# Slot owners computed in two passes, and the second feed-forward's expert weights loaded and split during the output projection

### What does this kernel compute?

```python
def _L0_ffn_ref(hidden_states, gate_w, w_gate, w_up, w_down):     # E, F, TOP_K = 8, 176, 2
    logits = x @ gate_w.T
    probs = softmax(logits); top_w, sel = top_k(probs, TOP_K)
    top_w = top_w / sum(top_w); w_te = zeros(t, e).at[.., sel].add(top_w)
    g = einsum('td,edf->tef', x, w_gate); u = einsum('td,edf->tef', x, w_up)
    out = einsum('tef,efd->td', silu(g) * u * w_te[:, :, None], w_down)

x = x + 0.5 * _L0_ffn_ref(_layernorm(x), ...)
x = x + _L0_attn_ref(_layernorm(x), Wq, Wk, Wv, Wo)      # RoPE, softmax(q k' + causal) v, Wo
x = x + 0.5 * _L0_ffn_ref(_layernorm(x), ...)
```

### What was edited?

**Owners.** `FIRST` = 16. The tables are split by slot tile: `at_first` holds the columns of slot tiles 0 to 15 for all four lots, `at_later` those of the other 55 for two lots at a time, and `at_row` now holds all four lots. TensorE runs 64 matmuls of 32 columns into `ps_first`, then 64 of 110 columns into `ps_later`, so `at_row` is used twice. VectorE makes `token_i` and `pair_i` of the first 16 tiles after the first pass, and the rest after it has packed the experts. `slots_ready` counts to 2; GpSimd waits for 1 ahead of gather 0 and for 2 ahead of gather 16. The difference `gap` moves behind the slots, and the four ops of the mixing weights move from ahead of the ranks to behind the one-hots of the second pass's first two lots.

**Gather buffers.** `XDEEP` = 16 buffers of rows instead of 8: GpSimd's stream is now gathers 0 to 19 with scatter 0 behind gather 19, and 19 scatters at the end.

**Weights.** Loading and splitting move into a class `Weights` whose arrays outlive a phase. In the first feed-forward nothing moves. For the second, SP issues all 24 loads at the start of the output projection, and GpSimd splits the eight experts there. Two `Semaphores` scopes are added.

```diff
+XDEEP = 16
+FIRST = 16
+class Weights:
+    def load(self, sp, e):
+        raw = self.gu_lo[:, e, :, :].bitcast(F32)
+        sp.dma_start(raw[:, :, 0:F], self.w_gate[e, :, :].rearrange("(k p) f -> p k f", p=P)).then_inc(self.gu_in[e], 16)
...
+    def split(self, pool):
+        own = Own(pool, self.own)
+        for e in range(E):
...
+            pool.wait_ge(self.gu_in[e], 32)
+            own.then_wait(pool.tensor_copy(self.gu_hi[:, e, :, :], gu_raw))
+            pool.tensor_tensor(self.gu_lo[:, e, :, :], gu_raw, self.gu_hi[:, e, :, :].bitcast(F32), ALU.subtract).then_inc(self.parts, 1)
...
-            load_weights(0)
-            load_weights(1)
+            if load_here:
+                weights.load(sp, 0)
+                weights.load(sp, 1)
...
+            if load_here:
+                weights.split(pool)
...
                 if token is not None:
+                    if j + XDEEP + 1 == FIRST:
+                        pool.wait_ge(slots_ready, 2)
                     wait(pool, xT_ready, j + 2)
-                    gather((j + DEEP + 1) % DEEP, token)
+                    gather((j + XDEEP + 1) % XDEEP, token)
...
-            dve.tensor_tensor(gap[:], best[:, 1, :], best[:, 0, :], ALU.subtract).then_inc(gap_ready, 1)
-            dve.wait_ge(egap_ready, 1)
...
+            for lot in range(LOTS):
+                own.inc(dve.tensor_tensor(at_row[:, lot, :, :], count_lot[:], slot_p[:, LOT * lot:LOT * (lot + 1)].unsqueeze(1).to_broadcast([P, P, LOT]),
+                                          ALU.is_equal))
+                tile_hits(at_first[:, lot, :, :], lot, 0, FIRST, first_hot_ready)
+            later_hits(0)
+            later_hits(1)
+            dve.wait_ge(egap_ready, 1)
...
+            dve.wait_ge(first_owned, 1)
+            owners(ps_first, 0, FIRST)
+            later_hits(2)
+            later_hits(3)
...
+            dve.wait_ge(later_owned, 1)
+            owners(ps_later, FIRST, SLOT_TILES)
...
+                pe.wait_ge(first_hot_ready, lot + 1)
+                mm = pe.matmul(ps_first, at_row[:, lot, :, i % LOT], at_first[:, lot, :, i % LOT], start=(i == 0), stop=(i == TOPK * NT - 1))
+            mm.then_inc(first_owned, 1)
...
+                pe.wait_ge(later_hot_ready, lot + 1)
+                mm = pe.matmul(ps_later, at_row[:, lot, :, i % LOT], at_later[:, lot % 2, :, i % LOT], start=(i == 0), stop=(i == TOPK * NT - 1))
...
@@ output_phase
         @block.sync
+            for e in range(E):
+                weights.load(sp, e)
...
+        @block.gpsimd
+        def _(pool):
+            weights.split(pool)
```

149 lines of the change are left out of this document (74 added, 75 removed).

### Where does the old version spend its time?

The page is one execution under the profiler, slowest core; times in us unless marked ns, Lnnn a source line. Parts: engine busy times, 40 slices in busy tenths (PEclk is TensorE's granted clock), DMA queues, the critical chain, the costliest instruction groups (busy, mean ns, idle before and its releaser), DMA issues. The chain is left out here.

```text
span 1249.4 us, 23740 instructions
## 1 busy us (share of the span) xinstructions
PE 1011.6 (81%) x6870; PEld 638.4 (51%) x6870; DVE 853.0 (68%) x2600; ACT 643.0 (51%) x1318; POOL 586.9 (47%) x756
## 2 busy tenths in 40 slices
PE   1647998973888389999999999999986559999850
PEld 1426997863777123333333333333265328988740
DVE  5684444434999498899899898989357674444437
ACT  1503555543777216676666666666764305555530
POOL 0936777774999302222222222222213907777750
PEclk9957999995999659999999999999988658999975
DMA  6802333334565511111111111110003503333349
GB/s 216 260 0 81 104 105 103 105 103 149 157 176 159 157 60 42 58 57 60 57 57 58 55 52 59 60 38 2 2 2 94 180 5 104 105 102 106 103 138 345
DMA packets 84523, 121.17 MB, mean 97 GB/s; under 512 B 10921, under 2 KB 63921, under 8 KB 81201
## 3 DMA queue, kind: packets, MB, share of 16 engines
q1 hardware_dynamic: 63424, 75.08, 18.9%
q0 software_dynamic: 13632, 37.24, 9.3%
q10 hardware_dynamic: 7344, 7.34, 1.7%
HBM read 75.51 MB, written 43.78 MB: 95 GB/s over the span
## 5 line engine op out<-in xcount | busy, mean ns | idle before, releaser
L1309 ACT ACTIVATE a_probs<-a_ps_s 128x1024 f32<-128x1024 f32 (+3 forms) x384 | 294.3, 813 | 175.2 <-PE a_ps_s L1341 174.0
L1224 POOL TENSOR_SCALAR_AFFINE_SELECT a_probs<-a_probs 128x256 f32<-128x256 f32 x256 | 102.5, 406 | 371.8 <-ACT a_probs L1309 369.1
L1242 DVE CUSTOM_DVE_ANT_0 a_unused<-a_ps_m,const_sb 128x128 bf16<-128x128 f32 (+3 forms) x512 | 234.2, 485 | 29.0 <-PE a_ps_m L1326 19.1
L1326 PE MATMUL a_ps_m<-st_k,st_q 96*128 96x512 bf16 (+3 forms) x768 | 220.5, 346 | 23.9 <-PEq L158 16.6
L1244 DVE TENSOR_REDUCE a_max_a<-a_ps_m 128x1 f32<-128x512 f32 x256 | 175.7, 686 | 14.1 <-PE a_ps_m L1326 13.9
L357 POOL DMA_INDIRECT v_sb<-xn_dram,f_token_i x142 | 137.6, 969 | 97.7 <-DVE f_token_i L468 55.0
L1341 PE MATMUL a_ps_s<-st_q,st_k 98*128 98x512 bf16 (+3 forms) x768 | 181.5, 330 | 1.5 <-ACT a_probs L1309 1.4
L1326 PEld LDWEIGHTS a_ps_m<-st_k,st_q 96*128 96x128 bf16 x768 | 68.1, 98 | 197.1 <-DVE a_max_a L1244 55.7
L492 DVE TENSOR_TENSOR f_h<-f_ps_gu,f_sg 128x176 f32<-128x176 f32 x142 | 48.4, 341 | 173.7 <-ACT f_sg L560 172.6
L1354 PE MATMUL a_ps_ctx<-a_probs,a_v_st 128*32 128x512 f32 (+3 forms) x1536 | 164.5, 500 | 1.3 <-POOL a_probs L1224 0.6
L361 POOL DMA_INDIRECT y_dram<-v_sb,f_pair_i x142 | 140.1, 987 | 43.3 <-issue 37.8
(11 more groups left out here) (183 smaller groups left out, 2013.9 us busy)
## 6 DMA issues: line engine op xcount, KB each, us to landing
xn_dram<-v_sb SPq DMA_DIRECT2D x64, 128.0 KB, 4.0
v_sb<-y_dram SPq DMA_DIRECT2D x32, 256.0 KB, 5.6
st_q<-qk_dram SPq DMA_DIRECT2D x16, 384.0 KB
st_k<-qk_dram SPq DMA_DIRECT2D x16, 384.0 KB
st_q<-y_dram SPq DMA_DIRECT2D x16, 256.0 KB, 3.1
st_k<-y_dram SPq DMA_DIRECT2D x16, 256.0 KB, 3.5
qk_dram<-st_rT_hi SPq DMA_DIRECT2D x16, 256.0 KB, 3.0
qk_dram<-st_rT_mid SPq DMA_DIRECT2D x16, 256.0 KB, 3.4
```

The source lines that it names most:

```text
L1224: pool.affine_select(out=tri, in_=tri, compare_op=ALU.is_ge, fill=zero, base=0, pattern=[[0, 2], [1, P]], channel_multiplier=-1).then_inc( ...
L1242: dve.tensor_tensor_reduce(unused[:, bank, 0:nk], ps, cst("mask")[:, HALF - nk:HALF], 1.0, NEG, ALU.add, ALU.max, at).then_inc(taken, 1)
L1309: act.activation(probs[:, s % 4, :, 0:nq], ps_s[s % 2][:, :, 0:nq], ACT.Exp, scale=float(HD) ** -0.5).then_inc(exp_done, 1)
L1326: pe.matmul(ps_m[bank][:, 0:nk], q_st[b][0:MAX_ROW, h, P * i:P * i + P], k_st[b][0:MAX_ROW, h, k0:k0 + nk], start=True, stop=True).then_in ...
```

### How fast was the old version?

| | us |
|---|---|
| three runs, median | 1250.35 (1248.92 to 1251.62) |
| the profiled execution, its own time | 1251.13 |
| its span, first to last instruction | 1249.4 |
| TensorE busy | 1011.6 (81%) |
| VectorE busy | 853.0 (68%) |
| ScalarE busy | 643.0 (51%) |
| GpSimd busy | 586.9 (47%) |
| first gather of the first feed-forward starts | 99.22 |
| first gather of the second | 1028.21 |

### What was predicted before the run?

GpSimd's gathers and scatters were taken to bound the expert loop, so an earlier first gather shortens the kernel. Gains of 9.2 us (first feed-forward) and 20.1 (second), together 29.3, took 1250.35 to 1221 us, range 1214 to 1232.

### What happened to the run time?

New time over old: 0.976, so faster.

The changed kernel takes **1219.45 us** (median of four runs, 1218.55 to 1221.54), against 1249.9 for the kernel before on the same chip: a ratio of 0.976 with a 95% interval of 0.974 to 0.978. The forecast was 1221 with a range of 1214 to 1232. A later comparison of the same two kernels on another occasion gave 0.977 (0.975 to 0.978), with 1219.64 us; its profile is called "the changed kernel again" here.

What follows compares the result with a forecast made beforehand.

Steps and rivals of the forecast that it cites:

- GpSimd sets the loop: Expert loop: GpSimd's gathers and scatters, 2.57 us a pair, set its length; a microsecond earlier first gather saves one.
- The owner stage: First one-hot op to first gather, both feed-forwards: 14.0 us instead of 22.25, so 8.3 us less each.
- T + 11.4: End of TensorE's first owner pass at 0.147 us a matmul; T is the start of the first one-hot op.
- Mixing weights: Routing: moving these ops off the path to the slots saves 2.35 us in the first feed-forward, 2.8 in the second.
- The second front: Second feed-forward without weight loads and splits: normalising idles 9.5 us less (5 to 11), routing chain 1.5 less (0.5 to 2.5).
- Splits under the output projection: GpSimd's eight splits, 34.9 us, just fit beside the output projection; charge 0.5 us, bounds 0 and 6.5.
- Small costs: Charges: 0.45 us for each semaphore exit, 0.5 a feed-forward for gathers beside one-hots, 0.5 each for the loop's tail.
- The rival of 10%: Output projection: GpSimd's splits and VectorE hinder each other, adding 4 to 6 us, 1226 us in all; chance 10%.
- owner matmuls at 0.266: Owner stage: matmuls keep 0.266 us each, so the gather comes 6.7 us later in each feed-forward, 1234 us; chance 10%.
- a front that keeps its length: Second feed-forward's front: store latency or TensorE at half clock replaces the load traffic, 1230 us; chance 8%.
- a loop of TensorE's: Expert loop: TensorE sets it and early gathers only wait, 4.3 us remain of 10.6 a feed-forward, 1234 us; chance 5%.
- The clock gate: Expert loop: the gate doesn't open, TensorE runs tiles at half clock, slower than before, 1275 us; chance 4%.

Runs made afterwards that it cites:

- the probe for 110 columns: Changed kernel plus 32 matmuls of 110 columns behind each second owner pass, strided or side by side: 0.206, 0.09, 0.20, 0.09 us a matmul; only its trace is used.
- the owners alone: Changed kernel, but the second feed-forward loads and splits its expert weights in its own front and routing, as before: 1232.34 us, 0.987 of before.
- weights alone: Kernel before, with only the second feed-forward's expert weights loaded and split in the output projection; one owner pass, 8 row buffers: 1237.38 us, 0.990 of before.

### Why was the prediction right, step by step?

**GpSimd sets the loop**: shown. First gather to last scatter stayed at 180.5 to 180.9 us with an earlier start, 16 or 12 buffers, or a quarter fewer matmuls, and grew only by waits for y or for turned rows and by stretched gathers. That made "a microsecond earlier at the gather is a microsecond of the kernel" hold, less what the earlier gathers lose beside VectorE's ops.

**The owner stage**, 8.3 us: 99.22 - 76.97 = 22.25 became 13.74, 8.5 less. Every part of VectorE's sum was met within about 0.1 us (1.98 and 1.66 a lot, 0.8 for the mixing weights, 0.8 for the owners); the op for `gap`, which the sum had in it, stands ahead of the first one-hot op. The term for TensorE was wrong in the safe direction: 0.147 us a matmul were taken from the duration of the weight load, and the matmuls went by at 65 ns each, in proportion to the columns. **The recorded 147 ns are how long one load takes, not how often one can start**; sixteen loads, 164 ns each, fitted in 1.1 us. By the rule of the Trainium skill ("TensorE: Matmul & The Clock Gate", Part 3) that a load overlaps only when the row group differs, they would have gone by at 0.17; load and matmul share all 128 rows here, and the trace disagrees. It goes with Part 2 of that page of the Trainium skill, by which a load may also run ahead into a background buffer. That the stream of strided columns makes the 0.266 is shown by the probe for 110 columns. The rule of the Trainium skill ("SBUF — State Buffer", Door 1) on steps beyond eight bf16 elements is borne out in its direction for the moving columns, a factor of 2.3; for the weights, with the same steps, the pace shows next to nothing of it. The second pass ended at T + 23.1, where the prediction has "near T + 23"; its own terms, T + 11.4 and 64 x 0.21, would have made T + 24.8. Gather 16 never waited.

**Mixing weights**, 2.35 + 2.8 us: this step failed. The move is worth 0.95 and, with the splits gone, 0.37, and what the ops cost where they stand now, 0.80 each, was counted (as 0.9). The kernel times can't tell the move from none. What failed is pricing it by the wait's length, from the counts to the scans, across an op that another engine stretches.

**The second front**, 9.5 + 1.5: under-sized, which hid the step above. From the memset to the hot sum it went from 39.4 to 26.6 us, 12.8 less. ScalarE's last normalising op ends 10.1 earlier, 9.3 of that its idle time (9.5 forecast). The logits behind it take 1.2 less, which the kernel with the owners alone shows too, loads and splits and all, so that is no effect of the change to the weights. VectorE's choice of experts, with no splits beside it, takes 1.5 less (7.05 to 5.52). From the hot sum on the absent splits give another 2.6 (10.04 to 7.45, weights alone). So the absence of GpSimd's splits was worth some 4 us where the sum had 1.5, and most of the 2.8 us that were put down to the mixing weights here was theirs. Forecast and measured for the whole stretch: 22.1 and 24.3.

**Splits under the output projection**, +0.5: +0.92 and +0.39, right. Beside GpSimd's splits VectorE's three large kinds of op last as before. Lines of before and of the changed kernel:

```profile
L1525 DVE TENSOR_TENSOR x_sb<-o_ps_o,x_sb 128x256 f32<-128x256 f32 x32 | 13.2, 413 | 1.7 <-PE o_ps_o L1480 1.5
...
L1575 DVE TENSOR_TENSOR x_sb<-o_ps_o,x_sb 128x256 f32<-128x256 f32 x32 | 13.2, 411 | 2.0 <-PE o_ps_o L1530 1.8
```

An expert took 4.42 us, and GpSimd was done before VectorE. For these ops the Trainium skill ("SBUF — State Buffer", Who interferes with whom) agrees with the trace: with one SBUF input they don't contend. But the phase has small ops that the prediction left out: scalings of 8 elements that make the norm's terms, of a kind that also stretches in the routing above. They last 0.17 us before, up to 1.24 in the changed kernel again and 1.57 in the weights alone; in the kernels with splits in this phase they add 0.1 to 2.3 us. The rival of 10% was thus right that the two can hinder each other, and wrong on the ops and the size: the phase grew by 0.4 to 1.0 us in eleven profiles, not by 4 to 6. The twelfth, of the weights alone, grew by 3.7, 2.3 of it in these ops.

**Small costs**: the exit of the first feed-forward cost 1.75, not 0.45, of which the scope is 0.4 to 0.5. The rest comes with the longer row of scatters, which the sum did not have. Gathers beside one-hots cost nothing against before, not 0.5: the first one lasts 1.18 us, but it lasted 1.17 before, and all 142 issues together last 138.6 to 138.7 us in place of 138.8 to 138.9. The tail cost nothing in one profile and 2.0 us in the other, the one with a dip of the clock. The prediction had named waits for y in the tail as a sign of being wrong, and an output phase of no more than 40.5 us as a sign of being right. In the first profile neither went its way (2.0 us of waits, 41.3 us), and each cost little.

**Rivals**: owner matmuls at 0.266, a front that keeps its length, and a loop of TensorE's are each contradicted by rows above. The clock gate opened as before. That the sum came within 2 us is part luck: against the forecast the exits came out 2.6 us longer, the second front 2.2 shorter, and the clock moved a stretch that the change does not touch by 2 either way. These happened to cancel. The mixing weights, 3.8 us too high in the sum, and the splits beside VectorE, 2.6 too low, cancelled as well.

### What carries over to other kernels?

Find the engine whose issues stand at a fixed distance, and price everything ahead of its first issue; then look at what the earlier start now falls beside. Don't price an op, or a wait, from a stretch in which another engine slows it: the slowness stays when the op leaves. Take pace from start to start, never from a recorded duration, and lay the moving columns of a matmul side by side when TensorE is late.
